# Two tiles of normalisation ahead in the gating stage, and smaller buffers in attention

## The chip, the cores and the metric

One Trainium2 chip, all 8 of its cores. Each core runs the same program on its own two sequences (2 x 2048 rows of 2048 float32 numbers), with no traffic between cores; the weights are given to each core whole. The metric is device time in microseconds of the slowest core, lower is better. Engines are called by the profile's short names: PE (TensorE, with PEld for its weight loads), DVE (VectorE), ACT (ScalarE), POOL (GpSimd) and SP (SyncE, which here only issues DMAs).

## What is computed

A "macaron" block: half a feed-forward block, attention, half a feed-forward block, each behind a layer norm. Cut to what matters:

```python
def ffn(x):                                     # x is already normalised once
    thought = layer_norm(x)[:, -1, :] @ agg_w + agg_b      # last row of each sequence only
    for _ in range(4):
        t = gelu(layer_norm(thought) @ d1_w + d1_b)
        thought = thought + (t @ d2_w + d2_b)
    broadcast = (thought @ bc_w + bc_b)[:, None, :]
    gate = sigmoid(x @ gate_w + gate_b)                    # every row
    return layer_norm(x + gate * broadcast)

def attn(x):        # 16 query heads, 4 key/value heads of 128, rms norm, rotary, softmax
    ...
    return encoded @ out_kernel

x = x + 0.5 * ffn(layernorm(x))
x = x + attn(layernorm(x))
x = x + 0.5 * ffn(layernorm(x))
```

## The kernel before

A small class records instructions engine by engine in the order of the Python code. Each engine works through its own list in that order. `op` puts a wait in front of an instruction for whatever last wrote what it reads, and for whatever last read or wrote what it writes; names such as `("xnbf", slot)` stand for buffers. DMAs are issued by SP, ACT or POOL and stand in the list of the engine that issues them; their waits are that engine's waits. `barrier` makes every engine wait for all work recorded so far, DMAs included.

`ffn` runs twice (x to xs1, and xs2 to y). It first works on the two last rows alone (the "thought" steps, which stream the large weights through `win`), and then gates every row: for each of the two sequences, 16 tiles of 128 rows. The gating stage is written in three pieces, with the whole gate weight resident in `wbig`:

- `stageA(s, it)` (L354) loads the tile into `xt` (SP; 3 slots), takes its statistics on DVE (L227 to L238, with two small ACT steps, L215 and L218, that give one over the standard deviation), normalises it on ACT into `xf32` (L361), casts it on DVE into `xnbf` (L366), transposes it in 16 pieces on PE into `pB` (L245) and copies that on DVE into `xfm` (L249). xf32, xnbf and xfm have 2 slots each.
- `stageB(s, it)` (L371) is 64 matmuls of 128x512 (L376), in four groups of 16, each closed by a bias matmul (L305), into `pD0` and `pD1`.
- `stageC(s, it)` (L383) takes two exponentials on ACT out of pD0 and pD1 (L391), and then, on DVE over 128x2048 numbers each: add one (L395), reciprocal (L398), times the broadcast row (L400), plus xf32 (L403), statistics again, a normalisation on ACT (L407), times gOB (L412), plus bOB (L415), plus the tile itself (L418). ACT issues the store of the tile (L421; in the profile all DMAs have the line of the helper, L97).

The loop sets the order of the whole stage:

```python
stageA(s_, 0)                      # L553
for it_ in range(TT):
    stageB(s_, it_)
    if it_ + 1 < TT:
        stageA(s_, it_ + 1)
    stageC(s_, it_)
```

`attn` has, for each sequence, a pass for queries and keys (`a_proj` L738, `a_rope` L754, query weights in wbig, key weights in `kvt`; the rotated queries go through `qbuf`, 2 slots, to DRAM), a pass for values (L887, value weights in kvt), and a pass `c2` over 16 tiles of queries and 16 heads (scores L809, softmax L814, transposes of the probabilities L841 into `probsT`, values L859 into `encT`), closed for each tile by the out-projection (L920), its addition to the tile (L927) and a store from ACT. The output weights are loaded into wbig by POOL (behind the value weights in POOL's list) as soon as the query pass has read wbig for the last time. A barrier stands only at the end of `attn`.

Of the kernel before, what the change touches and what calls it, by code (L numbers as in the profile page):

```python
# [10 lines left out]
BF16 = mybir.dt.bfloat16  # L11
AF = mybir.ActivationFunctionType
ALU = mybir.AluOpType
# [109 lines left out]
def build_nc(cfg):  # L123
    S, T, D, HF, HD = cfg["S"], cfg["T"], cfg["D"], cfg["HF"], cfg["HD"]
    NH, NKV, KSTEPS = cfg["NH"], cfg["NKV"], cfg["KSTEPS"]
    G = NH // NKV
    KT = D // 128
    TT = T // 128
    KVW = NKV * HD
    assert KVW <= 512  # L130
    DC = D // min(512, D)
    CB = min(2048, HF)
    KB = min(1024, T)
    NKB = T // KB
    QSC = 1.0 / math.sqrt(HD)
    NEG_CQC = -1.02 * math.sqrt(KVW * 128.0 / HD)
    NHX = max(NH, 4)
# [33 lines left out]
    with ExitStack() as st:  # L171
        b = B(nc, st)
# [23 lines left out]
        st6 = sb("st6", [128, 3, NHX, 6])  # L196
        sth2 = sb("sth2", [128, 3, NHX, 2])
        st2 = sb("st2", [128, 3, 2])
        mu = sb("mu", [128, 3])
        rr = sb("rr", [128, 3])  # L200
        nmr = sb("nmr", [128, 3])
        n1 = sb("n1", [128, 3])
        n2 = sb("n2", [128, 3])
        msh = sb("msh", [128, 3, NHX])
        xnbf = sb("xnbf", [128, 2, max(D, CB)], BF16)
        xfm = sb("xfm", [128, 2, KT, 128], BF16)
# [46 lines left out]
        def ffn(src, src_name, dst, dst_name, prep):  # L253
            tag = "_" + dst_name
            with ExitStack() as sc:
# [71 lines left out]
                def ln2row(state_ap, state_key, g2, g2k, b2, b2k, eps):  # L327
                    ln_stats(state_ap, state_key, 2, eps, rows=2)
                    b.op("vector", lambda e: e.tensor_scalar(
                        ua[0:2, 0:D], state_ap, mu[0:2, 2:3], rr[0:2, 2:3],  # L330
                        ALU.subtract, ALU.mult),
                        reads=[state_key, ("mu", 2), ("rr", 2)], writes=[("u1",)])
# [21 lines left out]
                def stageA(s, it):  # L354
                    slot = it % 2
                    xsl = it % 3
                    tkey = ("xt", xsl)
                    b.dma("sync", xt[:, xsl, :], src[s, it * 128:(it + 1) * 128, :],
                          reads=[(src_name, s, it)], writes=[tkey])
                    ln_stats(xt[:, xsl, :], tkey, slot, 1e-5, neg_mu_r=True)  # L360
                    b.op("scalar", lambda e, slot=slot, xsl=xsl: e.activation(  # L361
                        xf32[:, slot, :], xt[:, xsl, :], AF.Identity,
                        bias=nmr[:, slot:slot + 1], scale=rr[:, slot:slot + 1]),
                        reads=[tkey, ("nmr", slot), ("rr", slot)],
                        writes=[("xf32", slot)])
                    b.op("vector", lambda e, slot=slot: e.tensor_copy(  # L366
                        xnbf[:, slot, 0:D], xf32[:, slot, :]),
                        reads=[("xf32", slot)], writes=[("xnbf", slot)])
                    transpose_tile(xnbf[:, slot, 0:D], ("xnbf", slot), slot)

                def stageB(s, it):  # L371
                    slot = it % 2
                    for c in range(DC):
                        p, off, pk = PD(c)
                        for kt in range(KT):
                            b.op("tensor", lambda e, c=c, kt=kt, p=p, off=off, slot=slot: e.matmul(  # L376
                                p[:, off:off + 512], xfm[:, slot, kt, :],
                                wbig[:, kt, c * 512:(c + 1) * 512],
                                start=(kt == 0), stop=False),
                                reads=[("xfm", slot), ("wbig",)], writes=[pk])  # L380
                        bias_mm(p, off, pk, 96, c * 512, 128)

                def stageC(s, it):  # L383
                    slot = it % 2
# [18 lines left out]
                    b.op("vector", lambda e, slot=slot: e.tensor_tensor(  # L403
                        u0[:, 0:D], u0[:, 0:D], xf32[:, slot, :], ALU.add),
                        reads=[("u0",), ("xf32", slot)], writes=[("u0",)])
# [21 lines left out]
                ln_stats(ua[0:2, 0:D], ("u1",), 2, 1e-5, rows=2)  # L427
                b.op("vector", lambda e: e.tensor_scalar(ua[0:2, 0:D], ua[0:2, 0:D],
                                                         mu[0:2, 2:3], rr[0:2, 2:3],
                                                         ALU.subtract, ALU.mult),  # L430
                     reads=[("u1",), ("mu", 2), ("rr", 2)], writes=[("u1",)])
                ln_stats(ua[0:2, 0:D], ("u1",), 2, 1e-6, rows=2)
                b.op("vector", lambda e: e.tensor_scalar(ua[0:2, 0:D], ua[0:2, 0:D],
                                                         mu[0:2, 2:3], rr[0:2, 2:3],
                                                         ALU.subtract, ALU.mult),
                     reads=[("u1",), ("mu", 2), ("rr", 2)], writes=[("u1",)])
# [124 lines left out]
        def attn(src, src_name, dst, dst_name):  # L561
            with ExitStack() as sc:
# [87 lines left out]
                qbuf = sbl("qbuf", [128, 2, D], BF16)  # L650
# [9 lines left out]
                probsT = sbl("probsT", [128, 2, TT, 128], BF16)  # L660
                encT = sbl("encT", [128, NH, 128], BF16)
# [92 lines left out]
                def a_rope(s, it):  # L754
                    slot = it % 2
                    for c in range(DC):
# [9 lines left out]
                             qbuf[:, slot, :], ("qbuf", slot), QSC, True, it, slot)  # L766
                    for k in range(KT):
                        b.op("tensor", lambda e, k=k, slot=slot: e.transpose(  # L768
                            pB[:, k * 128:(k + 1) * 128],
                            qbuf[:, slot, k * 128:(k + 1) * 128], ident[:, :]),  # L770
                            reads=[("qbuf", slot), ("ident",)], writes=[("pB",)])
                    b.op("vector", lambda e, slot=slot: e.tensor_copy(
                        qbuf[:, slot, 0:D], pB[:, 0:D]),
                        reads=[("pB",)], writes=[("qbuf", slot)])
                    b.dma("scalar", qrope[it * 128:(it + 1) * 128, :],
                          qbuf[:, slot, :], reads=[("qbuf", slot)],
# [93 lines left out]
                for s in range(S):  # L870
# [25 lines left out]

                    b.dma("gpsimd", wbig[:, 0:NH, :], okv[:, :, :], writes=[("wbig",)])

                    c2_load(0)
                    for it in range(TT):  # L900
# [24 lines left out]
                        for c in range(DC):  # L925
# [6 lines left out]
                              reads=[("u1",)], writes=[(dst_name, s, it)])  # L932
            b.barrier()
# [33 lines left out]
```

How the kernel before makes its waits and increments, by code:

```python
    def _wait(self, eng, tok):  # L44
        if tok is None:
            return
        sem, val = tok
        d = self.waited[eng]
        k = id(sem)
        if d.get(k, 0) >= val:
            return
        getattr(self.nc, eng).wait_ge(sem, val)
        d[k] = val
# [25 lines left out]
    def op(self, eng, emit, reads=(), writes=()):  # L79
        skip = eng == "tensor"
        self._dep_waits(eng, reads, writes, skip_same=skip)
        inst = emit(getattr(self.nc, eng))
        self.cnt[eng] += 1
        inst.then_inc(self.sem[eng], 1)
        tok = (self.sem[eng], self.cnt[eng])
        self._record(tok, reads, writes)
        return tok
# [1 line left out]
    def dma(self, q, dst, src, reads=(), writes=()):  # L89
        Q = self.dmaq[q]
        i = Q["i"]
        Q["i"] = (i + 1) % len(Q["sems"])
        sem = Q["sems"][i]
        if Q["tot"][i]:
            self._wait(q, (sem, Q["tot"][i]))
        self._dep_waits(q, reads, writes)
        inst = getattr(self.nc, q).dma_start(dst, src)
        Q["tot"][i] += 16
        inst.then_inc(sem, 16)
        tok = (sem, Q["tot"][i])
        self._record(tok, reads, writes)
        return tok
```

## Time and profile before

| what | value |
|---|---|
| median of the runs | 11485.09 us (2 runs: 11466.78 and 11503.4) |
| the profiled execution, its own time | 11443.08 us |
| its span, first to last instruction, slowest core | 11441.5 us |
| spans of the 8 cores | 11337.1 to 11441.5 us |
| busy, share of the span | PE 49%, DVE 42%, ACT 21%, POOL 1% |
| gating stages, four sequences | DVE busy some 78% of each |

Rows of a timeline give the start in us, the duration in us, engine, line, operation, tile written and tiles read, shapes, the number of instructions that were merged (x16), and in brackets how long the engine had been idle before and who released it.

### The profile page before, as it was taken

To read this page: it belongs to the slowest core of one execution; us is meant where nothing else is said; L and a number is where in the kernel's file an instruction comes from. 1 tells how busy PE (TensorE), PEld (TensorE's weight loads), DVE (VectorE), ACT (ScalarE), POOL (GpSimd) and SP (SyncE) were. 2 spreads that over 40 slices of the span, in tenths; PEclk is the share of its full clock that TensorE was granted. 3 is DMA by queue.
4 is the path that set the end of the run, shared out by engine and by line. 5 is a ranking of instruction groups with operands and counts; after the bars stand their busy time and mean duration, and the time that the engine had idled before them with its cause. 6 is when DMAs were issued, how large, how long until landed. Compare 5 with 4: busy or idle time off the path is not lost.

```text
span 11441.5 us, 109620 instructions; the slowest of 8 cores (11337.1 to 11441.5 us)
## 1 busy us (share of the span) xinstructions
PE 5648.7 (49%) x35422; PEld 2809.0 (25%) x35888; DVE 4806.2 (42%) x7928; ACT 2448.4 (21%) x3596; POOL 142.0 (1%) x227
## 2 busy tenths in 40 slices
PE   2224555443421334677773334777754555544443
PEld 0001111211110112455451112445431111111111
DVE  1000003777775555444343555444430000177777
ACT  0000000111110000466660001566640000011111
POOL 0000000000000000000000000000000000000000
PEclk7667777666665666889996666999986777766666
DMA  8997675111102003100003003000017666611111
GB/s 139 167 210 204 213 218 138 44 41 48 52 26 63 28 28 74 57 32 34 33 23 76 28 21 101 38 31 34 33 40 182 216 219 219 182 44 52 43 46 41
DMA packets 478688, 1005.64 MB, mean 88 GB/s; under 512 B 15268, under 2 KB 351140, under 8 KB 445348
## 3 DMA queue, kind: packets, MB, share of 16 engines
q10 hardware_dynamic: 205056, 419.45, 11.3%
q1 hardware_dynamic: 172808, 419.48, 11.3%
q0 software_dynamic: 100256, 159.66, 9.2%
q8 instruction: 292, 4.78, 0.2%
q14 instruction: 276, 2.26, 0.1%
HBM read 973.60 MB, written 184.55 MB: 101 GB/s over the span
## 4 chain that ended last, share of the span: by engine, by line
DVE 34%; PE 29%; DMA 21%; issue 10%; ACT 5%; DVEq 1%; another core or an unknown queue 1%; ACTq 0%; POOL 0%; POOLq 0%; SPq 0%
DVE u L398 7%; PE pB L841 5%; PE pD L743 4%; PE pC L859 4%; PE pD L920 4%; DVE st L227 4%; DVE xnbf L836 3%; PE pD L474 3%; DMA win_y<-d1bf 3%; PE pD L521 3%; DMA win_y<-d2bf 3%; DMA win_xs<-d2w 2%; DMA win_xs<-d1bf 2%; DMA win_xs<-d2bf 2%; PE pB L245 2%
## 5 line engine op out<-in xcount | busy, mean ns | idle before, releaser
L814 ACT ACTIVATE probs_at<-pD,cq_at 128x1024 bf16<-128x1024 f32 x1024 | 1137.0, 1111 | 608.9 <-DVE u L927 504.8
L376 PE MATMUL pD<-wbig,xfm 128*128 128x512 bf16 x4000 | 1042.6, 420 | 123.7 <-DVE xfm L249 113.4
L215 ACT ACTIVATE n<-n 128x1 f32<-128x1 f32 (+1 forms) x268 | 54.3, 203 | 4624.2 <-DVE n L212 4591.0
L245 PE MATMUL pB<-ident,xnbf 128*128 128x128 bf16 x2048 | 195.3, 272 | 1603.9 <-DVE xnbf L366 1444.8
L398 DVE RECIPROCAL u<-u 128x2048 f32<-128x2048 f32 x64 | 829.0, 12953 | 6.6
L841 PE MATMUL pB<-ident,xnbf 128*128 128x128 bf16 x8192 | 576.9, 227 | 516.0 <-DVE xnbf L836 487.0
L841 PEld LDWEIGHTS pB<-ident,xnbf 128*128 128x128 bf16 x8192 | 498.8, 102 | 763.7 <-issue 763.7
L846 DVE COPY probsT_at<-pB 128x1024 bf16<-128x1024 bf16 x512 | 354.0, 691 | 763.0 <-PE pC L859 695.4
L474 PE MATMUL pD<-win_xs,tfm_xs 128*2 128x512 bf16 x1024 | 361.3, 531 | 517.7 <-DMA win_xs<-d1w 295.0
L850 ACT ACTIVATE probsT_at<-pB 128x1024 bf16<-128x1024 bf16 x512 | 523.7, 1023 | 331.7 <-DVE probsT_at L846 145.5
L376 PEld LDWEIGHTS pD<-wbig,xfm 128*128 128x128 bf16 x4096 | 414.2, 106 | 689.8 <-issue 364.7
L809 PE MATMUL pD<-k_fm_at,xfm 128*128 128x512 bf16 x1822 | 527.1, 404 | 109.9 <-ACT probs_at L814 55.7
L245 PEld LDWEIGHTS pB<-ident,xnbf 128*128 128x128 bf16 x2048 | 171.4, 124 | 1645.7 <-issue 1638.6
L859 PE MATMUL pC<-probsT_at,v_tm_at 128*128 128x128 bf16 x8192 | 550.4, 221 | 34.8 <-ACT probsT_at L850 34.8
L743 PE MATMUL pD<-wbig,xfm 128*128 128x512 bf16 x1985 | 496.0, 413 | 107.1 <-DMA wbig<-qk 98.7
L249 DVE COPY xfm<-pB 128x2048 bf16<-128x2048 bf16 x128 | 156.7, 1224 | 881.2 <-PE pB L245 881.2
L531 DVE TENSOR_TENSOR u<-u,pD 2x512 f32<-2x512 f32 x32 | 21.6, 676 | 1171.6 <-PE pD L305 1168.5
L474 PE MATMUL pD<-win_y,tfm_y 128*2 128x512 bf16 x1024 | 360.6, 530 | 296.1 <-DMA win_y<-d1bf 293.5
L859 PEld LDWEIGHTS pC<-probsT_at,v_tm_at 128*128 128x128 bf16 x8192 | 487.3, 99 | 39.7 <-issue 39.7
L521 PE MATMUL pD<-win_xs,t2fm_xs 128*2 128x512 bf16 x1024 | 307.3, 470 | 371.5 <-DMA win_xs<-d2w 223.6
L768 PE MATMUL pB<-ident,qbuf_at 128*128 128x128 bf16 x512 | 59.7, 309 | 817.5 <-DVE msh L716 817.5
L920 PE MATMUL pD<-wbig,encT_at 128*128 128x512 bf16 x1984 | 441.5, 381 | 26.0 <-DVE encT_at L864 24.3
(183 smaller groups left out, 6777.6 us busy)
## 6 DMA issues: line engine op xcount, KB each, us to landing
xt<-xs SPq DMA_DIRECT2D x128, 1024.0 KB, 6.4
xs<-u ACTq DMA_DIRECT2D x64, 1024.0 KB, 3.9
win_y<-d1bf SPq DMA_DIRECT2D x32, 2048.0 KB, 10.8
win_y<-d1bf ACTq DMA_DIRECT2D x32, 2048.0 KB, 10.9
win_y<-d2bf SPq DMA_DIRECT2D x32, 2048.0 KB, 10.3
win_y<-d2bf ACTq DMA_DIRECT2D x32, 2048.0 KB, 10.3
win_xs<-d1bf SPq DMA_DIRECT2D x24, 2048.0 KB, 10.8
win_xs<-d1bf ACTq DMA_DIRECT2D x24, 2048.0 KB, 11.1
```

The lines of the kernel that those rows point to most:

```text
L245: b.op("tensor", lambda e, k=k: e.transpose(pB[:, k * 128:(k + 1) * 128], src_ap[:, k * 128:(k + 1) * 128], ident[:, :]), reads=[src_key, ...
L376: b.op("tensor", lambda e, c=c, kt=kt, p=p, off=off, slot=slot: e.matmul(p[:, off:off + 512], xfm[:, slot, kt, :], wbig[:, kt, c * 512:(c ...
L398: b.op("vector", lambda e: e.reciprocal(u0[:, 0:D], u0[:, 0:D]), reads=[("u0",)], writes=[("u0",)])
L474: b.op("tensor", lambda e, kt=kt, slot=slot, p=p, off=off: e.matmul(p[0:2, off:off + 512], tfm[:, kt, :], win[:, slot, kt, :], start=(kt = ...
L521: b.op("tensor", lambda e, kt=kt, g=g, cc=cc, slot2=slot2, p=p, off=off: e.matmul(p[0:2, off:off + 512], t2fm[:, kt, :], win[:, slot2, g * ...
L743: b.op("tensor", lambda e, c=c, kt=kt, p=p, off=off, slot=slot: e.matmul(p[:, off:off + 512], xfm[:, slot, kt, :], wbig[:, kt, c * 512:(c ...
L809: b.op("tensor", lambda e, h=h, kb=kb, c=c, kv=kv, p=p, kch=kch, slot=slot: e.matmul(p[:, c * kch:(c + 1) * kch], xfm[:, slot, h, :], k_fm ...
L814: b.op("scalar", lambda e, it=it, h=h, kb=kb, p=p, ps_=ps_: e.activation(probs[:, ps_, kb * KB:(kb + 1) * KB], p[:, 0:KB], AF.Exp, bias=cq ...
L841: b.op("tensor", lambda e, c=c, ps_=ps_: e.transpose(pB[:, c * 128:(c + 1) * 128], xnbf[:, ps_, c * 128:(c + 1) * 128], ident[:, :]), read ...
L850: b.op("scalar", lambda e, half=half, ps_=ps_: e.activation(probsT[:, ps_, :, :].rearrange("p a b -> p (a b)")[:, half:T], pB[:, half:T], ...
L859: b.op("tensor", lambda e, kt=kt, kv=kv, pv=pv, ps_=ps_: e.matmul(pv[:, 0:128], v_tm[:, kt, kv * 128:(kv + 1) * 128], probsT[:, ps_, kt, : ...
L920: b.op("tensor", lambda e, c=c, kt=kt, p=p, off=off: e.matmul(p[:, off:off + 512], encT[:, kt, :], wbig[:, kt, c * 512:(c + 1) * 512], sta ...
```

## The change

In `ffn`, stage A is cut in two. `stageA1` holds the load and the statistics, `stageA2` the normalisation, the cast, the transposes and the copy. Two whole tiles are prepared ahead of the loop. Within it, A1 of the tile two further on stands ahead of stage C, and A2 of that tile behind it. For this, xnbf and xfm get 3 slots (and the small statistics 4, the last for the two-row work); xf32 keeps 2. In `attn`, space is given back: qbuf has one slot, and probsT and encT lie in the space of kvt. As their names stay their own, two barriers keep them apart: one between the value pass and the load of the output weights, one at the end of each sequence.

```diff
-        xnbf = sb("xnbf", [128, 2, max(D, CB)], BF16)
-        xfm = sb("xfm", [128, 2, KT, 128], BF16)
+        xnbf = sb("xnbf", [128, 3, max(D, CB)], BF16)
+        xfm = sb("xfm", [128, 3, KT, 128], BF16)
...
-                def stageA(s, it):
-                    slot = it % 2
+                def stageA1(s, it):
+                    slot = it % 3
                     xsl = it % 3
                     tkey = ("xt", xsl)
                     b.dma("sync", xt[:, xsl, :], src[s, it * 128:(it + 1) * 128, :],
                           reads=[(src_name, s, it)], writes=[tkey])
                     ln_stats(xt[:, xsl, :], tkey, slot, 1e-5, neg_mu_r=True)
-                    b.op("scalar", lambda e, slot=slot, xsl=xsl: e.activation(
-                        xf32[:, slot, :], xt[:, xsl, :], AF.Identity,
+
+                def stageA2(s, it):
+                    slot = it % 3
+                    fsl = it % 2
+                    xsl = it % 3
+                    tkey = ("xt", xsl)
+                    b.op("scalar", lambda e, slot=slot, xsl=xsl, fsl=fsl: e.activation(
+                        xf32[:, fsl, :], xt[:, xsl, :], AF.Identity,
...
                     transpose_tile(xnbf[:, slot, 0:D], ("xnbf", slot), slot)
 
+                def stageA(s, it):
+                    stageA1(s, it)
+                    stageA2(s, it)
+
...
                     stageA(s_, 0)
+                    stageA(s_, 1)
                     for it_ in range(TT):
                         stageB(s_, it_)
-                        if it_ + 1 < TT:
-                            stageA(s_, it_ + 1)
+                        if it_ + 2 < TT:
+                            stageA1(s_, it_ + 2)
                         stageC(s_, it_)
+                        if it_ + 2 < TT:
+                            stageA2(s_, it_ + 2)
...
-                qbuf = sbl("qbuf", [128, 2, D], BF16)
+                qbuf = sbl("qbuf", [128, 1, D], BF16)
...
+                    kvflat = kvt.ap().rearrange("p a b -> p (a b)")
+                    probsT = kvflat[:, 0:2 * TT * 128].rearrange(
+                        "p (x a b) -> p x a b", x=2, b=128)
+                    encT = kvflat[:, 2 * TT * 128:2 * TT * 128 + NH * 128].rearrange(
+                        "p (a b) -> p a b", b=128)
...
+                    b.barrier()
                     b.dma("gpsimd", wbig[:, 0:NH, :], okv[:, :, :], writes=[("wbig",)])
...
                         b.dma("scalar", dst[s, it * 128:(it + 1) * 128, :], u1[:, 0:D],
                               reads=[("u1",)], writes=[(dst_name, s, it)])
+                    b.barrier()
             b.barrier()
```

DVE's list, in the gating stage of the first block, from the last operation of stage C of a tile (L418) to the first of the next tile's stage C (L395). Before:

```order
L418 TENSOR_TENSOR u<-u,xt 128x2048
L227 BN_STATS st<-xt 128x6 x4
L230 BN_AGGR st<-st 128x2
L233 COPY mu<-st 128x1
L212 TENSOR_SCALAR n<-st 128x1
L238 TENSOR_SCALAR nmr<-mu,rr 128x1
L366 CAST xnbf<-xf_xs 128x2048
L249 COPY xfm<-pB 128x2048
L395 TENSOR_SCALAR u<-xnbf 128x2048
```

The same stretch of the changed kernel, where these lines are L429, L372 and L406:

```order
L429 TENSOR_TENSOR u<-u,xt 128x2048
L372 CAST xnbf<-xf_xs 128x2048
L249 COPY xfm<-pB 128x2048
L227 BN_STATS st<-xt 128x6 x4
L230 BN_AGGR st<-st 128x2
L233 COPY mu<-st 128x1
L212 TENSOR_SCALAR n<-st 128x1
L238 TENSOR_SCALAR nmr<-mu,rr 128x1
L406 TENSOR_SCALAR u<-xnbf 128x2048
```

If the first row is stage C of tile it, cast and copy belong to tile it+2 in both kernels; the statistics belong to it+2 before, and to it+3 after.

PE's list in the same stage, from the transposes (L245) into the matmuls behind them (L376, after the change L386), with the semaphores that each waits for (S_vector is DVE's, S_scalar ACT's). Before, the matmuls are those of the tile that the transposes belong to:

```order
L245 MATMUL pB<-ident,xnbf 128x128 [waits S_vector]
L245 MATMUL pB<-ident,xnbf 128x128 x15
L376 MATMUL pD<-wbig,xfm 128x512 [waits S_vector,S_scalar]
L376 MATMUL pD<-wbig,xfm 128x512 x15
L305 MATMUL pD<-brows_xs,ones 128x512
```

After, the transposes are those of the tile one further on than the matmuls:

```order
L245 MATMUL pB<-ident,xnbf 128x128 [waits S_vector]
L245 MATMUL pB<-ident,xnbf 128x128 x15
L386 MATMUL pD<-wbig,xfm 128x512 [waits S_scalar]
L386 MATMUL pD<-wbig,xfm 128x512 x15
L305 MATMUL pD<-brows_xs,ones 128x512
```

The rows stand as they stood, but the first matmul no longer waits for DVE itself: its tile was copied into xfm a step earlier.

ACT's list over one step, from the second normalisation of stage C (L407, after the change L418) to the exponentials of the next tile (L391, after the change L402); xs<-u is the store of the finished tile. Before:

```order
L407 ACTIVATE u<-u,nmr,rr 128x2048
L97 DMA xs<-u 128x2048
L215 ACTIVATE n<-n 128x1
L218 ACTIVATE rr<-n 128x1
L361 ACTIVATE xf_xs<-xt,nmr,rr 128x2048
L391 ACTIVATE xnbf<-pD 128x1024 x2
```

After:

```order
L418 ACTIVATE u<-u,nmr,rr 128x2048
L97 DMA xs<-u 128x2048
L367 ACTIVATE xf_xs<-xt,nmr,rr 128x2048
L215 ACTIVATE n<-n 128x1
L218 ACTIVATE rr<-n 128x1
L402 ACTIVATE xnbf<-pD 128x1024 x2
```

The normalisation into xf32 (L367) now stands right behind the store, ahead of the two small steps, which belong to the tile after its own.

## Rows read from the trace of the kernel before

**Rows 1.** Windows: busy us (x instructions) of each engine, granted clock, DMA share, GB/s

```profile
2650.00:3278.00 628.00, 267.65 (x1155) 118.05 (x1176) 488.34 (x351) 96.99 (x112) 0.00 (x0) 0.69 0.12 45
```

**Rows 2.** Timeline of one tile's step, DVE and ACT, second sequence, first block

```profile
2695.75 1.22 DVE L395 TENSOR_SCALAR u<-xnbf 128x2048 f32<-128x2048 bf16 x1
...
2727.16 2.29 DVE L418 TENSOR_TENSOR u<-u,xt 128x2048 f32<-128x2048 f32 x1 [0.17 <-DVE u L415]
...
2734.18 2.09 ACT L361 ACTIVATE xf_xs<-xt,nmr,rr 128x2048 f32<-128x2048 f32 x1 [0.47 <-DVE nmr L238]
2736.38 1.23 DVE L366 CAST xnbf<-xf_xs 128x2048 bf16<-128x2048 f32 x1 [2.34 <-ACT xf_xs L361]
2739.72 1.22 DVE L249 COPY xfm<-pB 128x2048 bf16<-128x2048 bf16 x1 [2.12 <-PE pB L245]
2740.86 1.22 DVE L395 TENSOR_SCALAR u<-xnbf 128x2048 f32<-128x2048 bf16 x1
```

**Rows 3.** Timeline of DVE: first and fifteenth reciprocal of the first sequence, first block

```profile
1915.99 12.95 DVE L398 RECIPROCAL u<-u 128x2048 f32<-128x2048 f32 x1
...
2543.59 12.95 DVE L398 RECIPROCAL u<-u 128x2048 f32<-128x2048 f32 x1
```

**Rows 4.** Timeline of PE: transposes and gating matmuls, a sequence's first tile, then its third

```profile
2627.69 1.87 PE L245 MATMUL pB<-ident,xnbf 128*128 128x128 bf16 x16 [48.28 <-DVE xnbf L366]
2631.41 5.32 PE L376 MATMUL pD<-wbig,xfm 128*128 128x512 bf16 x15 [1.86 <-DVE xfm L249]
...
2692.64 1.87 PE L245 MATMUL pB<-ident,xnbf 128*128 128x128 bf16 x16 [25.81 <-DVE xnbf L366]
2696.47 5.22 PE L376 MATMUL pD<-wbig,xfm 128*128 128x512 bf16 x15 [1.97 <-DVE xfm L249]
...
2701.94 3.63 PE L376 MATMUL pD<-wbig,xfm 128*128 128x512 bf16 x16
...
2713.25 0.39 PE L305 MATMUL pD<-brows_xs,ones 1*128 1x512 bf16 x1
```

**Rows 5.** Timeline of DVE and ACT: the last tile of the second sequence, first block

```profile
3309.42 2.29 DVE L418 TENSOR_TENSOR u<-u,xt 128x2048 f32<-128x2048 f32 x1 [0.17 <-DVE u L415]
3311.79 0.33 ACTq L97 DMA_DIRECT2D xs<-u  x1
3312.21 2.14 ACT L391 ACTIVATE xnbf<-pD 128x1024 bf16<-128x1024 f32 x2 [7.76 <-DVE u L418]
3314.53 1.23 DVE L395 TENSOR_SCALAR u<-xnbf 128x2048 f32<-128x2048 bf16 x1 [2.82 <-ACT xnbf L391]
```

**Rows 6.** DMA issues: count, KB each, median us to landing

```profile
xt<-xs SPq DMA_DIRECT2D x128, 1024.0 KB, 6.4
xs<-u ACTq DMA_DIRECT2D x64, 1024.0 KB, 3.9
...
wbig<-gw POOLq DMA_DIRECT2D x2, 8192.0 KB, 54.5
...
wbig<-ok POOLq DMA_DIRECT2D x2, 8192.0 KB, 72.1
xfm<-qrope SPq DMA_DIRECT2D x32, 512.0 KB, 3.3
```

**Rows 7.** Timeline of DVE: start of the second sequence, first block

```profile
2637.81 1.23 DVE L366 CAST xnbf<-xf_xs 128x2048 bf16<-128x2048 f32 x1 [2.34 <-ACT xf_xs L361]
...
2650.93 1.22 DVE L395 TENSOR_SCALAR u<-xnbf 128x2048 f32<-128x2048 bf16 x1
```

**Rows 8.** Timeline in attention: value pass ends, first out-projection, first sequence's last loads and stores

```profile
4695.74 0.69 DVE L893 CAST v_tm_at<-pC 128x512 bf16<-128x512 f32 x1 [4.71 <-PE pC L887]
...
4762.88 13.76 PE L920 MATMUL pD<-wbig,encT_at 128*128 128x512 bf16 x62 [0.76 <-DVE encT_at L864]
...
6033.33 1.15 POOL L97 DMA_DIRECT2D wbig<-qk  x1 [1550.56 <-PE pD L920]
...
6034.52 0.36 ACTq L97 DMA_DIRECT2D xs<-u  x1
```

More of the change, by code:

```diff
@@ L195, in build_nc @@
         xt = sb("xt", [128, 3, D])
[L196 to L204, printed above, removed]
-        xnbf = sb("xnbf", [128, 2, max(D, CB)], BF16)
-        xfm = sb("xfm", [128, 2, KT, 128], BF16)
+        st6 = sb("st6", [128, 4, NHX, 6])
+        sth2 = sb("sth2", [128, 4, NHX, 2])
+        st2 = sb("st2", [128, 4, 2])
+        mu = sb("mu", [128, 4])
+        rr = sb("rr", [128, 4])
+        nmr = sb("nmr", [128, 4])
+        n1 = sb("n1", [128, 4])
+        n2 = sb("n2", [128, 4])
+        msh = sb("msh", [128, 4, NHX])
+        xnbf = sb("xnbf", [128, 3, max(D, CB)], BF16)
+        xfm = sb("xfm", [128, 3, KT, 128], BF16)
         u0 = sb("u0", [128, max(D, CB)])
@@ L327, in ln2row @@
                 def ln2row(state_ap, state_key, g2, g2k, b2, b2k, eps):
-                    ln_stats(state_ap, state_key, 2, eps, rows=2)
+                    ln_stats(state_ap, state_key, 3, eps, rows=2)
                     b.op("vector", lambda e: e.tensor_scalar(
-                        ua[0:2, 0:D], state_ap, mu[0:2, 2:3], rr[0:2, 2:3],
+                        ua[0:2, 0:D], state_ap, mu[0:2, 3:4], rr[0:2, 3:4],
                         ALU.subtract, ALU.mult),
-                        reads=[state_key, ("mu", 2), ("rr", 2)], writes=[("u1",)])
+                        reads=[state_key, ("mu", 3), ("rr", 3)], writes=[("u1",)])
                     b.op("vector", lambda e: e.tensor_mul(ua[0:2, 0:D], ua[0:2, 0:D], g2),
@@ L383, in stageC @@
                 def stageC(s, it):
-                    slot = it % 2
+                    slot = it % 3
+                    fsl = it % 2
                     xsl = it % 3
@@ L402, in stageC @@
                          reads=[("u0",), ("bcB",)], writes=[("u0",)])
-                    b.op("vector", lambda e, slot=slot: e.tensor_tensor(
-                        u0[:, 0:D], u0[:, 0:D], xf32[:, slot, :], ALU.add),
-                        reads=[("u0",), ("xf32", slot)], writes=[("u0",)])
+                    b.op("vector", lambda e, fsl=fsl: e.tensor_tensor(
+                        u0[:, 0:D], u0[:, 0:D], xf32[:, fsl, :], ALU.add),
+                        reads=[("u0",), ("xf32", fsl)], writes=[("u0",)])
                     ln_stats(u0[:, 0:D], ("u0",), slot, 1e-6, neg_mu_r=True)
@@ L659, in attn @@
                 ksb = probs[:, 1, 0:KVW]
-                probsT = sbl("probsT", [128, 2, TT, 128], BF16)
-                encT = sbl("encT", [128, NH, 128], BF16)
+                if KT * KVW >= (2 * TT + NH) * 128:
+                    kvflat = kvt.ap().rearrange("p a b -> p (a b)")
[3 more added lines that the diff above has]
+                        "p (a b) -> p a b", b=128)
+                else:
+                    probsT = sbl("probsT", [128, 2, TT, 128], BF16).ap()
+                    encT = sbl("encT", [128, NH, 128], BF16).ap()
                 def rms_rope(src_sb, src_sb_key, width, ctile, stile,
@@ L765, in a_rope @@
                     rms_rope(qsb, ("probs", 0), D, ctile, stile,
-                             qbuf[:, slot, :], ("qbuf", slot), QSC, True, it, slot)
+                             qbuf[:, 0, :], ("qbuf", 0), QSC, True, it, slot)
                     for k in range(KT):
-                        b.op("tensor", lambda e, k=k, slot=slot: e.transpose(
+                        b.op("tensor", lambda e, k=k: e.transpose(
                             pB[:, k * 128:(k + 1) * 128],
[L770 to L774, printed above, removed]
+                            qbuf[:, 0, k * 128:(k + 1) * 128], ident[:, :]),
+                            reads=[("qbuf", 0), ("ident",)], writes=[("pB",)])
+                    b.op("vector", lambda e: e.tensor_copy(
+                        qbuf[:, 0, 0:D], pB[:, 0:D]),
+                        reads=[("pB",)], writes=[("qbuf", 0)])
                     b.dma("scalar", qrope[it * 128:(it + 1) * 128, :],
-                          qbuf[:, slot, :], reads=[("qbuf", slot)],
+                          qbuf[:, 0, :], reads=[("qbuf", 0)],
                           writes=[("qrope", it)])
```

22 lines of the change are left out of this document (11 added, 11 removed).

## The prediction

> **What bounds the kernel now.** I read the busy time of each engine over the gating stages first. In one of them VectorE (DVE) is busy 488 of 628 us and TensorE (PE) 268 [rows 1]; the other three (two sequences in each of two feed-forward blocks) look alike. A sequence has 16 tiles, and the timeline of one tile shows its limit: one chain on DVE, from L395 at 2695.75 to the next tile's L395 at 2740.86, 45.1 us [rows 2]. It holds 33.7 us of stage C (L395 to the end of L418 at 2729.45) and then 11.4 us of stage A of the tile after the next, in which DVE stands still 2.34 us for ScalarE's normalised tile and 2.12 us for the transposes. From the first reciprocal of a sequence to its fifteenth are 627.6 us [rows 3], so 14 steps of 44.8.
>
> PE's timeline comes next. The transposes start after 25.81 us of idle, the 64 gating matmuls with their 4 bias matmuls follow 1.6 to 2.0 us later (they wait for DVE's copy into xfm), and at 2713.64 all are done, 27 us before stage C of their tile needs them [rows 4]. This is the cover on which everything hangs: the gating matmuls of tile it+1 run beside stage C of tile it. PE could be twice as slow here and nobody would see it.
>
> **What the change does to that order.** PE's list now reads: matmuls of tile it, transposes of tile it+2, matmuls of tile it+1. Before it read: matmuls of it, transposes of it+1, matmuls of it+1. In both, transposes stand ahead of the matmuls, but before, these transposes were let go ahead of stage C of tile it; now their cast stands on DVE behind the whole of stage C of tile it, as DVE's order is stage A1, stage C, stage A2. So the matmuls of tile it+1, whose input has been in SBUF for a whole tile, can't start until stage C of tile it is over, and stage C of tile it+1 waits for them. The cover is gone: the matmuls move from beside the chain into it.
>
> The second place is ScalarE. Its list now has the store of the finished tile ahead of the normalisation of tile it+2. The store waits for L418, and the trace of the last tile shows that what stands behind it waits too: L418 ends at 3311.71, the store is issued at 3311.79, and only at 3312.21 does the next activation start, 0.50 us after L418, although its matmuls were long done [rows 5]. So the normalisation isn't hidden under stage C's last three operations either.
>
> **The new step, from the end of L418.** 0.50 to the activation [rows 5]; 2.09 for it, 0.11 to the cast, 1.23 for the cast, and 2.0 to the end of the transposes (the copy behind them starts 2.11 after the cast) [rows 2]: 5.9 us. Then the matmuls, B. Then the second exponential: the pair and its hand-over took 2.32 [rows 5], of which one half with both hand-overs is about 1.35; the first half is done while PE works on the second half. The tail is 5.9 + B + 1.35, where it was 11.4.
>
> B isn't in the trace in this position. The tile shown took from 2696.1 (1.6 us after the transposes; one matmul record is missing) to 2713.64, 17.5 us: a first group at mixed clock, then three groups in 11.7 from 2701.94 [rows 4]. All at the higher of the two levels (2.4 GHz) it would be 4 x 3.9 = 15.6; all at the lower (1.2 GHz) twice that, 31.2. These are the ends. In the new place the 1.6 us between transposes and matmuls are gone. If the clock rises as late after the transposes' start as now, 1.6 us more of B fall on the low level, 3.5 matmuls at 0.46 for 0.23 us, so 18.3; if it rises at the same matmul as now, 17.5. I take 17.9, between the two and far from both ends.
>
> Tail: 5.9 + 17.9 + 1.35 = 25.2, so +13.8 us for each step. It applies to steps from tile 0 to tile 14; for the last step no stage A2 is left, and its matmuls stand ahead of nothing that waits, as now. 14 steps x 2 sequences x 2 blocks = 56: **+772 us** (11.5 x 56 = 644 with B at 15.6; 27.1 x 56 = 1,518 with B at 31.2).
>
> What lies beside it: the copy into xfm and the statistics of tile it+3 now fall into the wait for B. The xt load of tile it+3 is issued where it is now, when L418 of tile it has read the slot, but it is read at once and not a step later; it lands in 6.4 us [rows 6], about when the copy ends, and the 5 us of statistics then end some 11 us before B does. It costs nothing until landing takes some 18 us.
>
> **The start of a sequence.** Two stages A now stand ahead of the first matmuls. In the second sequence the cast of tile 1 ended at 2639.04 [rows 7]; with 0.14 and 1.87 for its transposes, B of 17.9 and 1.35, stage C of tile 0 starts at 2660.3 and not at 2650.93: +9.4, four times, **+37 us**.
>
> **Attention.** One q buffer in place of two costs nothing: its store has a whole tile to land before the next tile writes it. The barrier after the value pass stops scores that now start with no pause: the pass ended at 4696.4 [rows 8], the scores' q load then still has to be issued and takes 3.3 [rows 6], so about 4.6 us, twice (0 to 10 each). The output weights were loaded beside the value pass; now they are issued at 4696.5 and needed by the first out-projection, 4762.88 before and 4767 now. 54.5 us (the gate's load) to 72.1 (this one behind another) [rows 6] put its end at 4752 to 4770: hidden, or 3 us over. The row of 72.1 against 54.5 leaves open why it is slower. The Trainium skill's "SBUF — State Buffer" ("SBUF: two separate sides") says that a DMA issued by GpSimd is starved of descriptors while VectorE runs operations that take the shared port. By that rule this load, moved beside the softmax copies, could be late by more, and the first out-projection of a sequence with it; no run here shows by how much.
>
> The barrier at the first sequence's end makes the next weights' load wait for the last store: it left at 6033.33, the store goes at 6034.52 [rows 8] and lands in 3.9 [rows 6]: +5. The second one meets the barrier that was there. Together **+15 us** (0 to 50). The other edits (slot numbers, kvt's space for probsT and encT) put no instruction in.
>
> **The sum.** 772 + 37 + 15 = 824 on the profiled execution's 11,443: 12,267. On the median of the runs, 11,485, it is 12,309; that execution was the fastest of three. I forecast 12,290, 7% above. A run of this kernel tells about 2% from no change.
>
> **The rivals.**
> *Not slower: PE passes the waiting transposes.* If B of tile it+1 ran while the transposes of it+2 wait, the step would be DVE's chain as now, with 2.6 us of waiting for ScalarE (0.50 + 2.09) where 2.34 stand: 11,443 + 56 x 0.3 + 15, about 11,480. If the normalisation also passed the store, 2.3 x 56 = 130 less, 11,350. For it: the data of B are there. Against it: the one list per engine and, in [rows 5], an activation with all its data ready that stood behind the store. It decides as soon as B starts before the cast. The Trainium skill's "TensorE: Matmul & The Clock Gate" ("Step-by-step: what each phase is for") says that only weight loads are pulled ahead while matmuls keep program order; no row here has a ready matmul behind a waiting one. 3%.
> *The normalisation passes the store.* The step is then 0.50 + 2.09 shorter, x 56 = 145: 12,145. [Rows 5] speak against it. 4%.
> *The clock stays low.* PE now idles some 35 us ahead of each burst rather than 25.81. Were all of B at 1.2 GHz: 11,443 + 1,518 + 52, and 4 x 13 more for the starts, 13,065. Against it: after 48.28 us of idle the burst at 2627.69 rose as the others did: its first 15 matmuls took 5.32 us, those of the tile shown 5.22 [rows 4]. 5%.
> *The xt load decides.* 25 us to land instead of 6.4 would add 7 x 56 = 390: 12,680. It needs the load and the store of one tile, issued together now as before, to take four times their rows. 2%.
> The forecast keeps 86%. Its own spread is B's (0.7 us either way, beyond the 17.5 and 18.3: 39 us), attention's, and the 42 us between the profile and the median: 12,200 to 12,400, which leaves the rivals out. Slower by over 2%: forecast and last three rivals, 0.97. Within 2%: 0.02; faster by over 2%: 0.01.
>
> **What would show it.** Right: PE's gating matmuls start at the transposes' end, DVE waits some 13 us for the second exponential ahead of stage C's first operation (a wait for ScalarE, which waited for PE's bias matmul), 14 steps of 58.6 us per sequence, DVE's busy time unchanged, and the 27 us from the end of the matmuls to their tile's stage C shrunk to 1.4. Wrong: matmuls beside the reciprocal; a step near 45; an activation into xf ahead of L418's end; first groups of 16 matmuls near 7.8 with the next ones no shorter.

## The result and the profile after

The changed kernel takes 12,242.84 us (median of 11 runs, 12,230.21 to 12,314.24), and the kernel before 11,453.83 us on the same chips (10 runs, 11,438.02 to 11,503.4): a ratio of 1.0693, with a 95% interval of 1.0670 to 1.0715, or 789 us slower. The forecast was 12,290, from the mechanism given in it. In many executions the cores of one die show a lower granted clock than the others; where an experiment below left few executions without that, its number is the median span of the four cores of an undisturbed die, which is 11,396 to 11,402 us for before and 12,187 for after (some 55 below the runs' medians, which go by the slowest core), and only differences of such numbers are used.

First one tile's step on DVE, from the timeline of the kernel after (second sequence, first block; the bracket is DVE's idle time and its releaser). It answers to [rows 2].

```profile
2901.20 1.23 DVE L372 CAST xnbf<-xf_xs 128x2048 bf16<-128x2048 f32 x1 [2.74 <-ACT xf_xs L367]
2904.54 1.23 DVE L249 COPY xfm<-pB 128x2048 bf16<-128x2048 bf16 x1 [2.12 <-PE pB L245]
2906.20 3.08 DVE L227 BATCH_NORM_STATS2 st<-xt 128x6 f32<-128x512 f32 x4 [0.44 <-DMA xt<-x]
...
2922.67 1.23 DVE L406 TENSOR_SCALAR u<-xnbf 128x2048 f32<-128x2048 bf16 x1 [11.79 <-ACT xnbf L402]
...
2953.74 2.29 DVE L429 TENSOR_TENSOR u<-u,xt 128x2048 f32<-128x2048 f32 x1 [0.17 <-DVE u L426]
2958.76 1.23 DVE L372 CAST xnbf<-xf_xs 128x2048 bf16<-128x2048 f32 x1 [2.74 <-ACT xf_xs L367]
```

From cast to cast are 57.56 us; from reciprocal to reciprocal the steps lie between 57.3 and 58.4, most at 58.0, where 44.8 stood [rows 3]. Every operation lasts what it did before. What is new is one wait: L406, the first operation of stage C, stands still for 11.79 us, for an exponential.

PE's timeline of the same stretch tells what that exponential waited for; it answers to [rows 4].

```profile
2902.57 1.86 PE L245 MATMUL pB<-ident,xnbf 128*128 128x128 bf16 x16 [38.75 <-DVE xnbf L372]
2904.23 5.21 PE L386 MATMUL pD<-wbig,xfm 128*128 128x512 bf16 x16
...
2913.57 3.63 PE L386 MATMUL pD<-wbig,xfm 128*128 128x512 bf16 x16
...
2917.45 3.63 PE L386 MATMUL pD<-wbig,xfm 128*128 128x512 bf16 x16
...
2921.01 0.39 PE L305 MATMUL pD<-brows_xs,ones 1*128 1x512 bf16 x1
```

PE idles for 38.75 us ahead of the transposes. All that time the matmuls behind them could have run: their xfm was written a whole step earlier. Once the transposes are through, the matmuls follow with no gap, and L406 starts 1.27 us after the last bias matmul ends. Before, the same matmuls were done 27 us ahead of need.

ACT's timeline shows the second wait that the forecast put into the step.

```profile
2899.01 2.09 ACT L367 ACTIVATE xf_xs<-xt,nmr,rr 128x2048 f32<-128x2048 f32 x1 [7.80 <-DVE u L429]
...
2921.54 1.02 ACT L402 ACTIVATE xnbf<-pD 128x1024 bf16<-128x1024 f32 x1 [6.78 <-PE pD L305]
...
2956.10 0.36 ACTq L97 DMA_DIRECT2D xs<-u  x1
2956.57 2.09 ACT L367 ACTIVATE xf_xs<-xt,nmr,rr 128x2048 f32<-128x2048 f32 x1 [7.80 <-DVE u L429]
```

The row at 2956.10 is the store in ACT's list. Ahead of the normalisation behind it, whose data had been ready for most of a step, ACT idled 7.80 us; it starts 0.54 us after L429 ended at 2956.03: the same picture as at the last tile of before [rows 5].

The waits of a longer stretch (2850 to 3500) add this up over 11 steps: engine, group, releaser, then the sum of idle time, the count and the longest one. A mean is the first by the second: 12.2 us for L406.

```profile
PE pB L245 <- DVE xnbf L372: 426.5, 11, 39.1
DVE u L406 <- ACT xnbf L402: 134.0, 11, 12.5
...
ACT xf_xs L367 <- DVE u L429: 85.8, 11, 7.8
DVE xnbf L372 <- ACT xf_xs L367: 30.1, 11, 2.7
DVE xfm L249 <- PE pB L245: 23.6, 11, 2.5
DVE st L227 <- DMA xt<-x: 3.0, 10, 0.5
```

The stage as a whole, 14 steps in one row of the windows, as in [rows 1] (columns: stretch, its length, busy time of PE, PEld, DVE, ACT and POOL, granted clock, DMA share, GB/s):

```profile
2866.00:3678.00 812.00, 267.70 (x1169) 119.80 (x1191) 487.08 (x343) 98.21 (x110) 0.00 (x0) 0.65 0.10 35
```

PE and DVE are busy for the same 268 and 487 us as before, in 812 us instead of 628. No engine has more work; the work of two engines that lay side by side now lies end to end.

**Where the 789 us are.** Steps: from the first stage C of a sequence to its last took 663.8 us and takes 847.9, +184 for each of four sequences, 736. Starts: from the last reciprocal of a block's first sequence to the first of its second were 72.5 us and are 80.8 (+8.3; +7.8 in the second block). A block's first sequence, from PE's first matmul of its broadcast (L276) to its first reciprocal, went from 39 to 46 us, so some 31 for all four. That leaves 22 for attention. Its span, from POOL's issue of the first query weights to POOL's first load for the second block, grew by 11 us as a mean over the cores (4,956.0 to 4,967.1) in the two profiled executions; experiment 1 measures it by itself.

### The profile page after: what moved, and what is told of

The parts are those of the page before. It is cut to its first block, busy times and chain, and to the rows that moved or that the text cites. A ratio compares the mean times of both kernels' runs of the same rounds, so it can differ in the third digit from the quotient of the medians.

```text
span 12236.0 us, 108471 instructions; the slowest of 8 cores (12138.7 to 12236.0 us)
## 1 busy us (share of the span) xinstructions
PE 5584.2 (46%) x35422; PEld 2786.8 (23%) x35888; DVE 4815.5 (39%) x7928; ACT 2455.7 (20%) x3596; POOL 142.0 (1%) x227
## 4 chain that ended last, share of the span: by engine, by line
PE 34%; DVE 31%; DMA 20%; issue 7%; ACT 5%; DVEq 1%; another core or an unknown queue 1%; ACTq 0%; POOL 0%; POOLq 0%; SPq 0%
PE pD L386 7%; DVE u L409 7%; PE pB L862 5%; PE pD L764 4%; PE pC L880 4%; PE pD L942 4%; DVE xnbf L857 3%; PE pD L485 3%; PE pD L532 3%; DMA win_y<-d1bf 3%; DVE st L227 3%; DMA win_y<-d2bf 3%; DMA win_xs<-d2w 2%; DMA win_xs<-d1bf 2%; DMA win_xs<-d2bf 2%
## 5 line engine op out<-in xcount | busy, mean ns | idle before, releaser
L245 PE MATMUL pB<-ident,xnbf 128*128 128x128 bf16 x2048 | 196.8, 272 | 2493.2 <-DVE xnbf L372 2332.5
L386 PE MATMUL pD<-wbig,xfm 128*128 128x512 bf16 x4000 | 1012.6, 411 | 17.2 <-issue 14.6
L245 PEld LDWEIGHTS pB<-ident,xnbf 128*128 128x128 bf16 x2048 | 173.0, 124 | 2534.8 <-issue 2527.7
L867 DVE COPY kvt_at<-pB 128x1024 bf16<-128x1024 bf16 x512 | 353.8, 691 | 755.2 <-PE pC L880 687.1
L871 ACT ACTIVATE kvt_at<-pB 128x1024 bf16<-128x1024 bf16 x512 | 524.1, 1024 | 317.6 <-DVE kvt_at L867 151.7
L880 PE MATMUL pC<-kvt_at,v_tm_at 128*128 128x128 bf16 x8192 | 541.0, 219 | 37.6 <-ACT kvt_at L871 37.6
L764 PE MATMUL pD<-wbig,xfm 128*128 128x512 bf16 x1985 | 495.5, 413 | 105.9 <-DMA wbig<-qk 97.6
L386 PEld LDWEIGHTS pD<-wbig,xfm 128*128 128x128 bf16 x4096 | 413.2, 105 | 552.3 <-issue 193.4
L880 PEld LDWEIGHTS pC<-kvt_at,v_tm_at 128*128 128x128 bf16 x8192 | 478.3, 98 | 42.2 <-issue 42.2
L942 PE MATMUL pD<-wbig,kvt_at 128*128 128x512 bf16 x1984 | 441.7, 381 | 26.5 <-DVE kvt_at L885 24.8
```

Source lines behind the costliest of these rows:

```text
L245: b.op("tensor", lambda e, k=k: e.transpose(pB[:, k * 128:(k + 1) * 128], src_ap[:, k * 128:(k + 1) * 128], ident[:, :]), reads=[src_key, ...
L871: b.op("scalar", lambda e, half=half, ps_=ps_: e.activation(probsT[:, ps_, :, :].rearrange("p a b -> p (a b)")[:, half:T], pB[:, half:T], ...
L880: b.op("tensor", lambda e, kt=kt, kv=kv, pv=pv, ps_=ps_: e.matmul(pv[:, 0:128], v_tm[:, kt, kv * 128:(kv + 1) * 128], probsT[:, ps_, kt, : ...
L942: b.op("tensor", lambda e, c=c, kt=kt, p=p, off=off: e.matmul(p[:, off:off + 512], encT[:, kt, :], wbig[:, kt, c * 512:(c + 1) * 512], sta ...
```

## The experiments

My theory was that the matmuls of the next tile are held behind the transposes that wait for DVE, in PE's own list (13.2 us of each step or so), and that the store in ACT's list holds the normalisation (2.6 us). The rivals were a cost of PE's clock after longer idle time, a cost of the attention half, and that what is seen on PE would be there in another order too.

**1. The attention half alone** (e1, and the same kernel once more, e10). The kernel before, with this part of the change alone:

```diff
-                qbuf = sbl("qbuf", [128, 2, D], BF16)
+                qbuf = sbl("qbuf", [128, 1, D], BF16)
...
+                    b.barrier()
                     b.dma("gpsimd", wbig[:, 0:NH, :], okv[:, :, :], writes=[("wbig",)])
```

> The kernel before with the attention half of the change alone (one q buffer, probsT and encT in kvt's space, two barriers); the gating stages as before. Theory (the gating order makes the whole loss): the barriers cost 5 us twice and 5 once, so about +15 on 11,454, 11,470, between 0 and +50. Rival (the barriers and the later load of the output weights make a good part of the loss): +100 or more, above 11,550.

> The same kernel as the run with the attention half alone, again, for more undisturbed executions. Theory +15 (0 to +50) on the kernel before; rival +100 or more.

Measured: ratios to the kernel before of 1.0071 (1.0044 to 1.0098) and 1.0028 (1.0001 to 1.0054), which is 81 and 32 us. Undisturbed dies took 11,433 against 11,396, and 11,427 against 11,402: 37 and 25 us. The attention span of e10 is 4,966.4 as a mean over the cores, +10. So by dies and spans this half costs between 10 and 37 us, within the forecast's 15 (0 to 50). The whole executions of e1 alone (50 to 112 us) lie above that and would not exclude the rival's 100; those of e10 (1 to 62 us) do. The gating half has nearly all of the loss either way. Three rows of the timeline of after show its pieces:

```profile
5093.43 1.14 POOL L97 DMA_DIRECT2D wbig<-ok  x1 [213.84 <-issue]
...
5097.15 1.01 PE L830 MATMUL pD<-k_fm_at,xfm 128*128 128x512 bf16 x2 [6.46 <-DMA xfm<-qrope]
...
5165.27 13.76 PE L942 MATMUL pD<-wbig,kvt_at 128*128 128x512 bf16 x62 [0.76 <-DVE kvt_at L885]
```

The scores start behind the barrier after 6.46 us of waiting for their queries. The output weights are issued at 5093.43, and the first out-projection, at 5165.27, waits for DVE (0.76 us) and not for them. The DMA issues of after give their landing (count, KB each, median us), below the gate weights for comparison; it was 72.1 in [rows 6]:

```profile
wbig<-gw POOLq DMA_DIRECT2D x2, 8192.0 KB, 54.8
...
wbig<-ok POOLq DMA_DIRECT2D x2, 8192.0 KB, 54.9
```

**2. Another order of the same pieces** (e2, and once more as e9). The kernel after, with the matmuls of the next tile ahead of the transposes in PE's list; nothing else is changed. The transposes and their copy are taken out of stage A2, into stage A3.

```diff
+                    stageB(s_, 0)
                     for it_ in range(TT):
-                        stageB(s_, it_)
                         if it_ + 2 < TT:
                             stageA1(s_, it_ + 2)
                         stageC(s_, it_)
                         if it_ + 2 < TT:
                             stageA2(s_, it_ + 2)
+                        if it_ + 1 < TT:
+                            stageB(s_, it_ + 1)
+                        if it_ + 2 < TT:
+                            stageA3(s_, it_ + 2)
```

> The changed kernel with one thing moved: the transposes of tile it+2 stand on PE behind the matmuls of tile it+1 and not ahead of them. Theory: the matmuls run beside stage C again; a step is 33.4 us of stage C and 12.4 + 0.1 from the end of its last operation to the end of the next statistics (both read from the trace after), 45.9 where before has 44.85: +59 for 56 steps, +33 for the four starts, +13 for attention, 11,560. Rival (clock, slots, barriers or the store decide, and the order on PE nothing): it stays above 12,100.

> The same kernel as the run with the order on PE, again, for more undisturbed executions. 2.8 us a step more than before (47.67 for 44.85) x 56 = 158, four starts +33, attention +13: 204 above the kernel before, 11,658. The first expectation of 11,560 would need steps of 45.9.

Measured: e2 took 11,647.71 us at its best; e9 a ratio of 1.0153 (1.0111 to 1.0195), 11,632.8 at its best. Undisturbed dies took 11,562 to 11,583, some 610 less than after. The order in PE's list was the bulk of the loss; the theory holds in that. But e2 had been expected 90 lower than it came, and the timeline of its DVE says why:

```profile
2335.71 1.23 DVE L372 CAST xnbf<-xf_xs 128x2048 bf16<-128x2048 f32 x1 [2.74 <-ACT xf_xs L367]
...
2340.44 3.09 DVE L227 BATCH_NORM_STATS2 st<-xt 128x6 f32<-128x512 f32 x4 [0.16 <-DMA xt<-x]
...
2346.93 1.23 DVE L410 TENSOR_SCALAR u<-xnbf 128x2048 f32<-128x2048 bf16 x1 [1.81 <-ACT xnbf L406]
```

The matmuls are done in time, ahead of the transposes and 31 us before the L410 at 2346.93, as PE's timeline shows:

```profile
2315.81 0.39 PE L305 MATMUL pD<-brows_xs,ones 1*128 1x512 bf16 x1
2337.08 1.86 PE L245 MATMUL pB<-ident,xnbf 128*128 128x128 bf16 x16 [20.89 <-DVE xnbf L372]
```

Yet stage C still waits for its exponentials, now for 1.81 us. On ACT these stand behind the two small steps of the next tile's statistics, which wait for DVE:

```profile
2344.59 0.20 ACT L218 ACTIVATE rr<-n 128x1 f32<-128x1 f32 x1
2344.70 2.12 ACT L406 ACTIVATE xnbf<-pD 128x1024 bf16<-128x1024 f32 x2
```

The same pattern a third time, now in ACT's list: work that is ready stands behind work that isn't. My first expectation had overlooked it.

**3. The exponentials ahead of those small steps** (e8): e2 with the two exponentials of stage C as a piece of their own, stage E.

```diff
                     for it_ in range(TT):
+                        stageE(s_, it_)
                         if it_ + 2 < TT:
                             stageA1(s_, it_ + 2)
                         stageC(s_, it_)
```

> The run with the order on PE, and besides the two exponentials of tile it recorded ahead of the statistics of tile it+2, so that on ACT they no longer stand behind the two small steps of those statistics. In the trace of the run with the order on PE a step is 47.7, of which DVE waits 1.81 for these exponentials, where 45.9 was expected. Theory: that wait is the whole difference, so a step of 45.9 and 56 x 1.8 = 101 us less than that run (11,647 in its one undisturbed execution): 11,546. Rival (the difference is in the starts or in attention): no change against that run.

Measured: 1.0082 (1.0040 to 1.0125), 11,545.31 at its best, undisturbed dies 11,484, 99 below e9. DVE's timeline has a step of 45.58 us and no wait at stage C's first operation (L413):

```profile
2303.01 12.95 DVE L416 RECIPROCAL u<-u 128x2048 f32<-128x2048 f32 x1
...
2347.28 1.22 DVE L413 TENSOR_SCALAR u<-xnbf 128x2048 f32<-128x2048 bf16 x1
2348.59 12.95 DVE L416 RECIPROCAL u<-u 128x2048 f32<-128x2048 f32 x1
```

So the two-tile version can be brought back to within some 1% of before, by order alone. It isn't better than before: with PE hidden in both, DVE's own list and its waits are what is left. The starts of the sequences are still as long as in after (80.7 us between two sequences, where before has 72.5), and attention is still that of after.

**4. The normalisation ahead of the store** (e3): the kernel after, with A2's activation, as a piece of its own (stage N), recorded inside stage C.

```diff
                         reads=[("u0",), tkey], writes=[("u1",)])
+                    if it + 2 < TT:
+                        stageN(s, it + 2)
                     b.dma("scalar", dst[s, it * 128:(it + 1) * 128, :], u1[:, 0:D],
```

> The changed kernel with the normalisation of tile it+2 recorded ahead of the store of tile it on ACT; the order on PE as changed. Theory: it then runs beside stage C's last operations, and 0.50 + 2.09 of each of 56 steps go: -146, 12,097. Rival (the matmuls' place alone makes the step, the store's place is hidden): no change, 12,243. Rival (the store's place makes most of the loss): below 11,700.

Measured: 1.0582 (1.0547 to 1.0617), undisturbed dies 12,039 (12,008 to 12,057), 148 less than after, where 146 were expected. ACT's timeline has the normalisation ahead of the store, beside DVE's last operations of stage C:

```profile
2332.99 2.08 ACT L367 ACTIVATE xf_xs<-xt,nmr,rr 128x2048 f32<-128x2048 f32 x1
...
2340.42 0.36 ACTq L97 DMA_DIRECT2D xs<-u  x1
```

The second wait of the step is thus shown as well, but the step shrank by more than that wait. DVE's timeline has stage C's first operation (L411) after 54.79 us, and most steps take 54.6, 3.4 less than in after:

```profile
2306.63 1.23 DVE L411 TENSOR_SCALAR u<-xnbf 128x2048 f32<-128x2048 bf16 x1 [9.01 <-ACT xnbf L407]
...
2361.42 1.23 DVE L411 TENSOR_SCALAR u<-xnbf 128x2048 f32<-128x2048 bf16 x1 [8.87 <-ACT xnbf L407]
```

The transposes start 2.8 us sooner after stage C's last operation, which is the wait; and the matmuls take 0.6 us less, as their first group of 16 needs 4.9 to 5.1 us where after has 5.2 to 5.7. In 56 steps that makes 190 us and not 148. Where the other 40 went stays open, and that the total came so near to 146 is in part chance.

**5. Both together** (e4): e2's order and e3's normalisation.

```diff
+                    if it + 2 < TT:
+                        stageN(s, it + 2)
...
+                        if it_ + 1 < TT:
+                            stageB(s_, it_ + 1)
+                        if it_ + 2 < TT:
+                            stageA3(s_, it_ + 2)
```

> Both moves together. If the two terms simply added up, 146 below the run with the order on PE alone, about 11,415. Theory: with the matmuls hidden, the statistics of tile it+3 wait for its xt load, which is issued when stage C of tile it ends and in the trace after is there 7.7 us later; the normalisation then gains only some 0.4 us a step, 25 in all: about 11,535.

Measured: undisturbed dies 11,575, where e2 and e9 have 11,562 to 11,583. The gain of e3 is gone. DVE's timeline shows the step:

```profile
2304.61 1.22 DVE L376 CAST xnbf<-xf_xs 128x2048 bf16<-128x2048 f32 x1
...
2312.33 3.08 DVE L227 BATCH_NORM_STATS2 st<-xt 128x6 f32<-128x512 f32 x4 [3.15 <-DMA xt<-x]
...
2318.82 1.23 DVE L415 TENSOR_SCALAR u<-xnbf 128x2048 f32<-128x2048 bf16 x1 [1.81 <-ACT xnbf L411]
```

The cast no longer waits, and the statistics of the next tile now wait 3.15 us for their load instead: its slot comes free only when L438 (the L429 of after) has read it, and the load, there 7.6 us after L438's end, had lain under the wait for the normalisation in e2 and under the matmuls in e3. This is the load that my forecast had named as a rival; it decides only once the rest is gone. That the two savings don't add was expected, the level was not, for the 1.81 us of experiment 2 are in it.

**6. Every gating matmul twice**, in before (e5) and in after (e6). The second run of a group starts its sums anew, so the values stay; everything else is as it was.

```diff
-                        for kt in range(KT):
+                        for kr in range(2 * KT):
+                            kt = kr % KT
...
-                                start=(kt == 0), stop=False),
+                                start=(kt == 0), stop=st_),
```

> The kernel before with every gating matmul group run twice into the same sums (the second run starts them anew, so the numbers stay). This doubles the suspected cost where the theory says it is hidden: 15.5 us more matmuls per tile end before their tile's stage C, only the first tile of a sequence shows them, 4 x 15.5 = +62 on 11,454: 11,516. Rival (PE's matmuls already lie partly on the chain before): +400 or more.

> The changed kernel with every gating matmul group run twice. Theory: the matmuls lie in the chain for 56 steps and for the four starts, so all of it shows: 60 x 15.5 = +930 on 12,243, 13,173. Rival (the step is made by ACT, DMA or DVE and the matmuls are hidden): +62, 12,305.

Measured: before grows by 70 us (undisturbed dies 11,471), after by 796 to 882 (12,983 to 13,069 on its three undisturbed dies). The timelines of PE, of e5 first:

```profile
2333.06 1.87 PE L245 MATMUL pB<-ident,xnbf 128*128 128x128 bf16 x16 [9.64 <-DVE xnbf L366]
2336.51 9.18 PE L377 MATMUL pD<-wbig,xfm 128*128 128x512 bf16 x32 [1.59 <-DVE xfm L249]
```

and of e6:

```profile
2329.09 1.86 PE L245 MATMUL pB<-ident,xnbf 128*128 128x128 bf16 x16 [38.74 <-DVE xnbf L372]
2330.75 8.94 PE L387 MATMUL pD<-wbig,xfm 128*128 128x512 bf16 x32
...
2354.60 7.08 PE L387 MATMUL pD<-wbig,xfm 128*128 128x512 bf16 x32
```

In before, PE's idle time shrinks from 25.81 to 9.64 us, and the step stays at 44.8: the matmuls are hidden, doubled or not, but for the first tile of each sequence (from one sequence's last reciprocal to the next one's first are 87.1 us, were 72.5). In after, the idle time stays at 38.74, and the step grows from 58.0 to 71.65. A doubled tile has 4 x (7.08 - 3.63) = 13.8 us more matmuls, and 13.65 of them reach the step: 764 us in 56 steps, and some 54 at the four starts (94.4 us for 80.8). My expectation had used 15.5 for a tile, four groups with their bias matmuls, and these aren't doubled. It is the clearest of the runs: the same work added on the same engine costs nothing in the one order and its full length in the other.

**7. Filling DVE's waits** (e7). From the kernel before, with its buffers and its attention. The statistics of tile it+2 go into stage C, where DVE waits for ACT's small steps; the normalisation goes ahead of the store; the transposes and matmuls of the next tile are let go right behind stage C's first operation; the cast stands last, and the exponentials of the next tile ahead of the store.

```diff
+                    if it + 1 < TT:
+                        transp(it + 1)
+                        stageB(s, it + 1)
                     b.op("vector", lambda e: e.reciprocal(u0[:, 0:D], u0[:, 0:D]),
...
+                    if ahead:
+                        for c in range(1, DC):
+                            bnst(xt[:, nx, :], ("xt", nx), nsl, c)
+                        rstd(nsl, 1e-5)
...
+                    if ahead:
+                        negmu(nsl)
+                        norm(it + 2)
...
+                    if it + 1 < TT:
+                        gexp(it + 1)
+                    if ahead:
+                        cast(it + 2)
                     b.dma("scalar", dst[s, it * 128:(it + 1) * 128, :], u1[:, 0:D],
```

> The kernel before (its buffers and its attention) with the idea of the change placed differently: tile it+2's statistics stand on DVE inside stage C of tile it, where DVE waits for ACT; its normalisation stands ahead of the store; its transposes and the matmuls of it+1 stand behind what they need; the exponentials of tile it+1 stand ahead of the store of tile it. Theory: DVE's waits of 0.70, 2.34, 0.70, 2.34 and 2.12 in each step go but for some 0.8, so a step of about 37.3 for 44.85: 7.5 x 60 = 450 less, 11,000. Rival (something else, the load of xt or ACT, then sets the step): 11,250 or more.

Measured: a ratio of 0.9547, with a wide interval (0.9352 to 0.9742); 11,029.92 us at its best, and undisturbed dies 10,956 against 11,396 to 11,402, 4% less. It beats both kernels. DVE's timeline:

```profile
2315.99 2.29 DVE L475 TENSOR_TENSOR u<-u,xt 128x2048 f32<-128x2048 f32 x1 [0.17 <-DVE u L472]
2318.20 1.22 DVE L388 CAST xnbf<-xf_xs 128x2048 bf16<-128x2048 f32 x1
2319.34 1.22 DVE L435 TENSOR_SCALAR u<-xnbf 128x2048 f32<-128x2048 bf16 x1
2321.54 1.22 DVE L249 COPY xfm<-pB 128x2048 bf16<-128x2048 bf16 x1 [0.98 <-PE pB L245]
2322.68 12.94 DVE L441 RECIPROCAL u<-u 128x2048 f32<-128x2048 f32 x1
...
2359.55 12.94 DVE L441 RECIPROCAL u<-u 128x2048 f32<-128x2048 f32 x1
```

The step is 36.87 us (37.3 expected). Of the 11.4 us that stage A took between two stages C, 0.98 of waiting and two operations are left. What normalising two tiles ahead can give is here: the matmuls are let go early, and the waits hold another tile's work.

Not tried was after's gating with before's attention.

## Why the prediction was right, step by step

- **The cover on PE, and its loss.** Right, mechanism and place. The matmuls start at the transposes' end and DVE waits for the exponential, 12.2 us on average, where some 13 were forecast. Experiments 2 and 6 show that it is PE's list, and not PE's speed. On this rested the low chance of the rival that matmuls pass waiting transposes. The Trainium skill's rule cited there ("TensorE: Matmul & The Clock Gate", "Step-by-step: what each phase is for"), that matmuls keep program order, is borne out by the 38.75 us in which ready matmuls stood behind the transposes.
- **The store holds the normalisation.** Right: 2.74 us from L429's end at 2898.46 to the cast, forecast 2.70; experiment 4 gives 2.6 by the whole time and 2.8 by its trace.
- **The tail of 25.2.** It measured 24.2 in the step shown, the first of its sequence (2898.46 to 2922.67), and 24.6 as a mean of that sequence. The mis-sized term is B: 17.17 (2904.23 to 2921.40) in that step, 17.5 as a mean, and not 17.9. I had placed the rise of the clock between "as late after the transposes' start" and "at the same matmul", 18.3 and 17.5. The first group, with no gap ahead of it, took 5.21 us for 16 matmuls and up to 5.7 in later steps, where 15 had taken 5.22 behind a gap of 1.97 [rows 4]. So the rise came at about the same matmul, the lower of my two bounds. That one tile was a thin base: in the same sequence of before the first group of 16 took 5.24 to 6.54 us, from the third tile on. The rest of the difference is 0.1 at the exponential and 0.2 at the transposes' end. A step lost 13.15 us and not 13.8, 56 steps 736 and not 772.
- **The starts.** 7 to 8.3 us each instead of 9.4 (31 and not 37), mostly for the same B.
- **Attention.** 15 forecast; 11 in the profiled executions, 22 by subtraction from the medians, 25 to 37 in the dies of experiment 1, 32 and 81 in its whole executions. This stays open within those bounds.
- **The load of the output weights.** I left open whether it is hidden. It is, with 17 us to spare (5093.43 + 54.9 = 5148.3, needed at 5165.27). Beside the softmax the load took 54.9 us, as long as the gate's load (54.8 in after). So the delay that I had set against it by the rule of the Trainium skill ("SBUF — State Buffer", "SBUF: two separate sides") doesn't show; for how much of that time VectorE held the shared port, no row says. The load's 72.1 before came behind another load of POOL's and beside the value pass.
- **The rivals.** No matmul and no normalisation passed what stood ahead of it. The clock rose to the higher level within each burst (later groups of 16 take 3.63 us, as before) though PE had idled for 39 us (the granted clock of the stage as a whole fell from 0.69 to 0.65). The xt load held DVE for 0.3 us a step, at most 0.5; in experiment 5, with the waits ahead of it gone, for 3.15.

The sum was 824 and came to 789 between the medians.

## What to carry to other kernels

Before work is moved behind another piece, read each engine's list as it will stand: what waits in it, and what that is ready stands behind it. Preparing a tile earlier gains nothing if its first instruction on PE, or a store in ACT's list, then waits for the end of the current tile; three of the four waits found here were of this kind, and each was removed by order alone. To see whether an engine's work is hidden, double it: here the same matmuls cost 70 us in one order and 800 or more in the other.

## What was not expected of the hardware

The cores of one execution differ by more than several of the effects studied here. In the profiled execution of before, the first matmul of the gating stage's broadcast starts at 1840.35 us on core 5 and at 1903.76 on core 3, after the same work on their weight streams. So 20 us between the spans of two executions say little; the steps of one tile, which agree within some 1 us, say much more.
